# Layer 1's node stage run group by group among layer 0's buckets

## The diff under test

For layer 0 under `is_local`, TensorE runs one step of a node group (transposes, hidden layer, scores) behind each bucket, and ScalarE runs the four copies of each group beside it. The steps use one set of tiles, in a free part of `edge`, and the two PSUM banks of `psR`, which the buckets do not use. VectorE signals every bucket that it has kept, in both layers. Layer 1 then has no node stage of its own under `is_local`. The groups keep their arithmetic; there is one buffer for each tile instead of two.

```diff
--- before.py
+++ after.py
@@ -237,6 +237,10 @@
         q_one_hots = [t.rearrange("p (g n s) -> p g n s", g=WG, n=P) for t in [edge[:, 9 * NC + h * HR_:9 * NC + (h + 1) * HR_] for h in range(4)] + [merge_bf[:, 0:HR_], edge[:, 4 * NC:4 * NC + HR_]]]
         iota_rows = y_edge[:, :, :, :].rearrange("p h k d -> p (h k d)").bitcast(i16)[:, 0:P * WIN].rearrange("p (n s) -> p n s", s=WIN)
 
+
+        beside = edge[:, 9 * NC + 4 * HR_:15 * NC].bitcast(f32)
+        x_beside, hT_beside, rT_beside = beside[:, 0:GH * D], beside[0:D, GH * D:GH * D + GH * P], beside[:, GH * D + GH * P:GH * D + 2 * GH * P]
+
         X = [work, cur]
         Y = [cur, work]
 
@@ -736,12 +740,34 @@
                         hidden(p_, u)
                         if not isinstance(p_, int) or p_ * GP + u > 0:
                             keep_ab(p_, u - 1)
-                act.wait_ge(x_piece_ready, L * PIECES + 1)
-                stage(0, 0)
-                stage(0, 1)
-                transposed(0, 0)
-                steps(act, 0, PIECES, node_piece)
-                keep_ab(PIECES - 1, GP - 1)
+                def node_stage():
+                    act.wait_ge(x_piece_ready, L * PIECES + 1)
+                    stage(0, 0)
+                    stage(0, 1)
+                    transposed(0, 0)
+                    steps(act, 0, PIECES, node_piece)
+                    keep_ab(PIECES - 1, GP - 1)
+                if L == 0:
+                    node_stage()
+                else:
+                    with act.If(is_local):
+                        act.nop()
+                    with act.Else():
+                        node_stage()
+
+                def node_beside(g):
+                    n = NG + g
+                    act.wait_ge(bucket_kept, (g + 1) * GH)
+                    wait(act, group_transposed, n)
+                    act.activation(x_beside, cur[:, bass.ds(g * (GH * D), GH * D)], ACT.Copy).then_inc(group_staged, 1)
+                    act.wait_ge(group_transposed, n + 1)
+                    wait(act, hidden_multiplied, n)
+                    act.activation(hT_beside, psR[0:D, 0, 0:GH * P], ACT.Copy).then_inc(hT_ready, 1)
+                    act.wait_ge(hidden_multiplied, n + 1)
+                    wait(act, scores_ready, n)
+                    act.activation(rT_beside, psR[:, 1, 0:GH * P], ACT.Relu, bias=bias[1][:, 0:1]).then_inc(rT_ready, 1)
+                    act.wait_ge(scores_ready, n + 1)
+                    act.activation(ab[:, bass.ds(g * GH, GH), :].rearrange("p h t -> p (h t)"), psR[:, 1, GH * P:GH * P + 2 * GH], ACT.Copy).then_inc(scores_kept, 1)
 
                 def odd_hot(p_, v):
                     act.wait_ge(crel_loaded[1], (L * TP + p_ + 1) * 16)
@@ -831,6 +857,8 @@
                     act.wait_ge(row_lane_loaded, 16)
                     steps(act, 0, T // 4, body_local)
                     store_messages(T - 1, 3)
+                    if L == 0:
+                        steps(act, 0, NG, node_beside)
                 with act.Else():
                     steps(act, 0, NS // 4, body)
 
@@ -844,7 +872,7 @@
                     act.dma_start(main[a:b, bass.ds(i * PW, PW)], cur[a:b, bass.ds(i * PW, PW)]).then_inc(output_stored, 16)
             for p_ in range(PIECES):
                 with act.If(is_local):
-                    act.wait_ge(bucket_kept, (p_ + 1) * PH)
+                    act.wait_ge(bucket_kept, HI + (p_ + 1) * PH)
                 with act.Else():
                     act.wait_ge(output_piece_ready, p_ + 1)
                 store_piece(p_)
@@ -1300,10 +1328,7 @@
                         ins = dve.tensor_scalar(to, summed[:, s, :], dinv[:, bass.ds(b, 1)], None, ALU.mult)
                     else:
                         ins = dve.scalar_tensor_tensor(to, summed[:, s, :], dinv[:, bass.ds(b, 1)], to, ALU.mult, ALU.add)
-                    if L == 1:
-                        ins.then_inc(bucket_kept, 1)
-                    elif isinstance(b, int) and b == HI - 1:
-                        ins.then_inc(x_piece_ready, PIECES)
+                    ins.then_inc(bucket_kept, 1)
 
                 def buckets(i):
                     for s in range(SLOTS):
@@ -1509,14 +1534,17 @@
                         pe.matmul(psG[:, 2 + slot(u), 0:GH * P], W[L][:, :], hT[slot(u)], start=True, stop=True).then_inc(hidden_multiplied, 1)
                         if not isinstance(p_, int) or p_ * GP + u > 0:
                             scores(p_, u - 1)
-                if L == 1:
+                def node_stage():
+                    transposes(0, 0)
+                    steps(pe, 0, PIECES, node_piece)
+                    scores(PIECES - 1, GP - 1)
+                if L == 0:
+                    node_stage()
+                else:
                     with pe.If(is_local):
                         pe.wait_ge(bucket_reduced, HI)
                     with pe.Else():
-                        pe.nop()
-                transposes(0, 0)
-                steps(pe, 0, PIECES, node_piece)
-                scores(PIECES - 1, GP - 1)
+                        node_stage()
 
 
                 pe.wait_ge(parts_ready, L + 1)
@@ -1611,6 +1639,26 @@
                                                 y_window[:, h, m * D:(m + 1) * D], start=m == 0, stop=m == 2)
                         ins.then_inc(y_taken, 1)
 
+                def node_beside(g, step):
+                    n = NG + g
+                    if step == 0:
+                        wait(pe, hT_ready, n)
+                        pe.wait_ge(group_staged, n + 1)
+                        pe.nop(nofuse=True)
+                        for b in range(GH):
+                            ins = pe.transpose(psR[0:D, 0, b * P:(b + 1) * P], x_beside[:, b * D:(b + 1) * D], ident[:, :])
+                        ins.then_inc(group_transposed, 1)
+                    elif step == 1:
+                        pe.wait_ge(hT_ready, n + 1)
+                        wait(pe, rT_ready, n)
+                        pe.matmul(psR[:, 1, 0:GH * P], W[1][:, :], hT_beside, start=True, stop=True).then_inc(hidden_multiplied, 1)
+                    else:
+                        pe.wait_ge(rT_ready, n + 1)
+                        wait(pe, scores_kept, n)
+                        for b in range(GH):
+                            ins = pe.matmul(psR[:, 1, GH * P + 2 * b:GH * P + 2 * b + 2], rT_beside[:, b * P:(b + 1) * P], att[1][:, :], start=True, stop=True)
+                        ins.then_inc(scores_ready, 1)
+
                 def sum_buckets(i):
                     for slot_ in range(SLOTS):
                         if isinstance(i, int) and i * SLOTS + slot_ >= HI:
@@ -1622,6 +1670,9 @@
                             ins = pe.matmul(psG[:, slot_, 0:MW], q_one_hots[slot_][:, r // WIN, :, r % WIN], windows[slot_][:, r, 0:MW],
                                             start=r == 0, stop=r == WG * WIN - 1)
                         ins.then_inc(bucket_summed, 1)
+
+                        if L == 0 and (slot_ >= GH or not isinstance(i, int) or i > 0):
+                            node_beside(i * (SLOTS // GH) - 1 + slot_ // GH, slot_ % GH)
 
                 def body(i):
                     for h in range(2):
@@ -1636,6 +1687,9 @@
                     steps(pe, 0, T // 2, spread_y)
                     pe.wait_ge(scaled_ready, (L + 1) * T)
                     steps(pe, 0, HI // SLOTS + 1, sum_buckets)
+                    if L == 0:
+                        for step in range(3):
+                            node_beside(NG - 1, step)
                 with pe.Else():
                     steps(pe, 0, NS // 2, body)
```

## What the kernel has to compute

```python
def _denoise_gcn_layer(x, row, col, noise, nbW, nbb, selfW, selfb, attW, attb):
    f1 = x[row]
    f2 = x[col]
    h1 = jax.nn.relu(f1 @ nbW + nbb)
    h2 = jax.nn.relu(f2 @ selfW + selfb)
    log_alpha = jnp.concatenate([h1, h2], axis=1) @ attW + attb
    u = jnp.clip(noise, EPS_NOISE, 1.0 - EPS_NOISE)
    gate = jax.nn.sigmoid(jnp.log(u) - jnp.log1p(-u) + log_alpha)
    mask = jnp.clip(gate * (ZETA - GAMMA) + GAMMA, 0.0, 1.0)[:, 0]
    rowsum = jax.ops.segment_sum(mask, row, num_segments=N_NODES) + EPS_DEG
    d_inv_sqrt = jnp.clip(rowsum ** (-0.5), 0.0, 10.0)
    vals = mask * d_inv_sqrt[row] * d_inv_sqrt[col]
    msg = vals[:, None] * f2
    return jax.ops.segment_sum(msg, row, num_segments=N_NODES)
x1 = _denoise_gcn_layer(x0, ...)   # weights of layer 0
x2 = _denoise_gcn_layer(x1, ...)   # weights of layer 1
```

## Where the time went without the edit

| | before |
| --- | --- |
| time, median of 3 runs | 6101.76 us (6094.67 to 6112.36) |
| the profiled execution | 6092.52 us, span 6090.7 us |
| mean granted TensorE clock | 0.684 |
| busy: TensorE / VectorE / ScalarE / GpSimd | 4148.6 / 5120.7 / 2501.2 / 1389.0 us |
| mean DMA rate | 184 GB/s |

### Profiler output for the unedited kernel

One profiled execution on the slowest core, in us unless ns is written; L12 is line 12 of the kernel. 1 busy time (PEld: TensorE's weight loads), 2 busy tenths in 40 slices (PEclk: granted clock), 3 DMA queues, 4 the chain that ended last, 5 costly groups with the idle time before them and its releaser, 6 DMA issues. The chain is left out here.

```text
span 6090.7 us, 161651 instructions
## 1 busy us (share of the span) xinstructions
PE 4148.6 (68%) x56330; PEld 3706.6 (61%) x56330; DVE 5120.7 (84%) x10244; ACT 2501.2 (41%) x5126; POOL 1389.0 (23%) x1562
## 2 busy tenths in 40 slices
PE   3777777776597888835554666888888355554666
PEld 2666666665456888825443666558888344444565
DVE  8999999999446999989998777229999799997776
ACT  2666656564134555425554000245555155551000
POOL 0000000000002333300000888303333100004887
PEclk9777777776555555566776999755555577777999
DMA  3000000000136777569997898336767499997888
GB/s 71 0 0 0 0 0 0 0 0 1 14 12 215 232 233 232 192 218 331 329 330 280 298 310 299 113 101 231 234 230 232 143 317 330 330 330 267 310 313 282
DMA packets 428686, 1120.74 MB, mean 184 GB/s; under 512 B 206962, under 2 KB 212707, under 8 KB 428023
## 3 DMA queue, kind: packets, MB, share of 16 engines
q1 hardware_dynamic: 316700, 549.97, 29.3%
q0 software_dynamic: 65856, 316.89, 15.1%
q10 hardware_dynamic: 46036, 252.74, 10.9%
HBM read 873.65 MB, written 279.36 MB: 189 GB/s over the span
## 5 line engine op out<-in xcount | busy, mean ns | idle before, releaser
L1610 PE MATMUL psG<-y_window,area 128*128 128x64 bf16 x14976 | 675.1, 218 | 774.4 <-DVE area L1256 620.4
L1610 PEld LDWEIGHTS psG<-y_window,area 128*128 128x128 bf16 x14976 | 631.3, 115 | 818.4 <-issue 504.5
L586 POOL DMA_INDIRECT work<-msg_d,widx x396 | 584.0, 1475 | 1643.4 <-issue 1605.7
L642 ACT ACTIVATE work<-iota,work 128x149 bf16<-128x149 f32 x2496 | 789.0, 406 | 0.0
L1429 PE MATMUL psG<-area,work 128*128 128x112 bf16 x2496 | 550.8, 390 | 338.0 <-DVE area L978 338.0
L1622 PE MATMUL psG<-work,edge 128*128 128x192 bf16 x4752 | 483.2, 263 | 306.9 <-DVE edge L1290 306.9
L1622 PEld LDWEIGHTS psG<-work,edge 128*128 128x128 bf16 x4752 | 448.0, 147 | 341.5 <-DVE edge L1290 259.9
L1429 PEld LDWEIGHTS psG<-area,work 128*128 128x128 bf16 x2496 | 357.4, 148 | 486.3 <-issue 341.3
L1422 PE MATMUL psG<-work,merge 128*128 128x148 bf16 x4992 | 546.3, 294 | 68.2 <-ACT work L642 68.2
L1422 PEld LDWEIGHTS psG<-work,merge 128*128 128x128 bf16 x4992 | 529.6, 132 | 90.9 <-issue 66.6
L816 ACT ACTIVATE work<-merge 128x1024 bf16<-128x1024 f32 x312 | 330.1, 1058 | 549.4 <-DVE merge L1266 549.4
(11 more groups left out here) (268 smaller groups left out, 8385.7 us busy)
## 6 DMA issues: line engine op xcount, KB each, us to landing
msg_d<-work ACTq DMA_DIRECT2D x312, 776.0 KB, 4.6
area<-rlo_d SPq DMA_DIRECT2D x312, 512.0 KB, 4.4
merge<-crel_d SPq DMA_DIRECT2D x312, 512.0 KB, 5.0
area<-crelp_d SPq DMA_DIRECT2D x312, 512.0 KB, 5.7
y_window<-y_d SPq DMA_DIRECT2D x312, 48.0 KB, 3.6
y_d<-cur SPq DMA_DIRECT2D x7, 1008.0 KB, 3.8
y_d<-work SPq DMA_DIRECT2D x7, 1008.0 KB, 4.8
work<-msg_d,widx POOLq DMA_INDIRECT x396, 6.2
```

Of the source, the lines that this page charges most:

```text
L586: pool.indirect_dma_start(out=windows[par][:, rows.start:rows.stop, :].rearrange("p s w -> p (s w)"), out_offset=None, in_=msg_d, in_offse ...
L642: ins = act.activation(below[:, h, k, :], iota_all[:, :], ACT.Sign, bias=keyf[:, bass.ds(t * CT + k, 1)], scale=-1.0)
L1610: ins = pe.matmul(psG[:, 2 * h + k // CH, k % CH * D:(k % CH + 1) * D], col_one_hots[:, h, k * P:(k + 1) * P], y_window[:, h, m * D:(m + 1 ...
```

## Timing with the edit

The edit saved 3.0% of the run time.

| | before | after |
| --- | --- | --- |
| time, median | 6100.96 us (6094.67 to 6112.36, 4 runs) | 5916.98 us (5913.82 to 5928.33, 4 runs) |
| ratio | | 0.9701, 95% interval 0.9684 to 0.9718 |
| span of the profiled execution | 6090.7 us | 5911.9 us |
| mean granted TensorE clock | 0.684 | 0.684 |
| busy: TensorE / VectorE / ScalarE / GpSimd | 4148.6 / 5120.7 / 2501.2 / 1389.0 us | 4043.7 / 5120.3 / 2507.6 / 1377.3 us |

The kernel is 184 us faster; the best case that the prediction had priced was 5942 us. In the changed kernel L1649, L1654 and L1659 are the node group's transposes, weight matmuls and score matmuls beside the buckets, L1670 the bucket matmuls.

A forecast was written before the change was run, and what follows sets the result against it. It took a chain through successive stages as the bound, with TensorE's room among the buckets deciding: at clock 0.7, 600 us plus 5 against 515 + 174 = 689, 85 us less. It predicted 6010 us, range 5935 to 6150.

The forecast's parts named there:

- the best case that the prediction had priced: Bucket stage of layer 0 with node work at clock 0.93: 160 us less, kernel near 5942 us.
- the node stage of layer 1 is on the path whole: Layer 1's node stage lies wholly on the end-setting chain; VectorE idles 173.99 us until the last scores are kept.
- one group's chain of about 5 us: Behind the last bucket of layer 0, only one node group's chain is left, about 5 us.
- TensorE has room among the buckets at full clock: In layer 0's bucket stage, three buckets and a group need about 8.5 us of TensorE at full clock, 14.6 at half.
- something else allows only 10.5 us for three buckets: In layer 0's bucket stage, VectorE and the window loads allow 10.5 us, so node work is free at full clock.
- More TensorE work will lower the clock: Node work in layer 0's bucket stage lowers TensorE's clock from 0.93 to something near the sort's, about 0.7.
- 12.2 us of three buckets and a group: Layer 0's bucket stage at clock 0.7: about 12.2 us per three buckets, 600 us for 49 groups.
- the 1 us of seams: Estimated extra TensorE time, some 1 us per three buckets and a node group in layer 0's bucket stage.
- The way to slower that it named: Gapless TensorE in layer 0's buckets locks at 0.50: 769 us replace 689, ending at 6182 us; chance of slower 0.21.
- 3.65 us for a bucket at half clock: TensorE's time for one bucket at half clock, 5.88 - 2.23 = 3.65 us, against 2.23 at full clock.

## Looking back

### Why the prediction was wrong

The prediction said: the node stage of layer 1 is on the path whole, 174 us, and all but one group's chain of about 5 us leaves it. That held. The wait of VectorE for the scores went from 173.99 to 4.45 us.

It said that TensorE has room among the buckets at full clock, because something else allows only 10.5 us for three buckets. The room was there: three buckets took 525.7/49 = 10.7 us before, and TensorE was idle for 169.3 us of the stage. What sets that pace it had half right. It named VectorE and the loads of the messages. VectorE was busy for 386 of the 525.7 us and waited 93 us for the gathered data; the gathers fill 517 us of the stage, with gaps of at most 0.3 us on GpSimd, which issues them.

**The main cause of the gain is that the node stage, 174 us on the path, went into TensorE's waits in the bucket stage: with it the bucket stage took 526.6 us, without it in the kernel before 525.7 us.** With the same steps run behind the last bucket instead, the kernel took 6233.8 us against 5917.0 and VectorE waited 306.3 us for them. With the steps left out, the bucket stage took 526.2 us and the kernel, 5931.7 us, was no faster. The clock has a part in it too: alone, the node stage kept TensorE busy for 173.0 us at 0.50, more than the 169.3 us that TensorE had idle, while among the buckets, at 0.97, it raised the busy time by 66 us.

The step that failed was the next: "More TensorE work will lower the clock", to about 0.7 as in the sort. It made 12.2 us of three buckets and a group, 600 us for the stage where 515 stood, and so took 85 us off the gain. Measured: clock 0.97 (it had been 0.93), (526.6 + 4.4)/49 = 10.8 us for three buckets and a group. The prediction had read clock against busy share across stages (76% at 0.71, 89% at 0.50) and had taken the one to be the cause of the other. The two runs on it say no. Each is one execution, but by the sums made ahead of them a fall to half clock would have cost over 300 us in either, and executions of one kernel differ by 10 to 24 us here. With the node matmuls beside the buckets doubled, TensorE was busy 94% of the stage at 0.96 and the kernel took 5926.8 us. With 24 bucket matmuls ahead of each step of the old node stage, TensorE was busy 100% at 1.00, where the stage alone, 100% busy too, had 0.50. The trace of the kernel before had a sign of this that was passed over: in layer 0's message stage TensorE is busy 342 of 731 us at a clock of 0.70, and in the bucket stage, busy 356 of 526 us, it has 0.93. Why the sort, the mask stage and the node stage alone are granted less stays open.

The Trainium skill says in "TensorE: Matmul & The Clock Gate", section "Part 1: The HAM clock gate", that "the default state is throttled, and activity releases the throttle". By that rule the added matmuls could only hold the clock up. The trace agrees in the direction: 0.97 up to the last bucket with the node work beside the buckets, once or doubled, and 0.91 to 0.95 in the four traces without it. The page speaks of how busy TensorE has been; here a stage busy for all of its 166.5 us stayed at 0.50, so busy time in the profile is not by itself what releases the clock, and the measurement decides.

The sum was also loose beside the clock. Its 12.2 us leave out the 1 us of seams that it had named; with them the gain at 0.7 comes to 37 us and not 85. At 0.93 its own numbers stay under the 10.5 us of the other engines, which gives 49 x 10.5 + 5 = 520 us for 689, so 169 us less and not 160, about 5933 us. The lower end of its range, 5935 us, thus lay above its own sum for node work that costs nothing. The way to slower that it named, a clock locked at 0.50 with the buckets held up, did not occur in either run with node work beside the buckets. Its 3.65 us for a bucket at half clock is near what the trace of the kernel before shows elsewhere, 24 bucket matmuls in 3.77 us at a clock of 0.53 (from 3358.78 us).

The gain was also larger than the node stage: 184 us of medians and 178.8 us of spans, against 169.6 us. Of the spans, 10 us are in layer 1's bucket stage, 536.4 us before and 526.4 us after. Nothing in the change touches that stage, and over six traces it took 526.4 to 537.7 us for the same work: 536.4 us with the node work left out, 537.7 us with it doubled, and the changed kernel has the shortest. GpSimd's time on the gathers moves with it, 433 us before and 423 us after. So these 10 us are of the size by which the stage differs anyway and are not to be counted as worth of the change; why the gathers took less time in that execution is not known.

### What to carry to other kernels

Where one engine waits for others all through a stage, a later stage whose inputs the first one produces bit by bit can be run one step at a time in those waits. Look at what paces the stage (here the gathers), count the idle time of the engine that gets the work (here 169 us of TensorE), and put one short step behind each unit of work, so that no step waits for its copy (in the changed kernel only the last group's steps did, 0.6 to 0.8 us each).

Do not read the granted clock as a price of load. Here it was higher for the same node work among the bucket matmuls than alone, so the work's busy time alone, 173 us, was no guide to what it costs in the other place, 66 us. It does not follow that matmuls should be added for the sake of the clock: with 72 unused bucket matmuls per group the node stage ran at 1.00 and took 392 us instead of 174.

### What the runs showed of the hardware that was not expected

- TensorE busy without a gap was granted 0.50 for 166.5 us with the node stage's matmuls alone (all of them fp32), and 1.00 for 385.5 us with 24 bf16 matmuls of 192 columns ahead of each step of the same work. Behind the bucket matmuls the stage alone began at 1.00 (3869.5 to 3877.5 us) and then fell to 0.50 while TensorE stayed busy (3877.5 to 4044 us).
- A node group alone costs 3.55 us; with 72 bucket matmuls among its steps, at full clock, it adds about 1.3 us. In the bucket stage of the changed kernel 528 node matmuls raised TensorE's busy time by 66 us only, 48 groups at 1.4 us, though their own rows add up to 107.1 us for 49 groups (45.1 + 37.0 + 25.0). The busy times of the rows overlap, and the bucket matmuls took less: their busy time fell from 357.7 us (241.6 + 59.9 + 56.2) to 339.3 us (229.4 + 56.2 + 53.7).
- The same 49 groups cost 0.9 us in the bucket stage and 4.45 us behind it (the stage itself differs by up to 10 us between traces without them), 174 us on their own with two sets of tiles, and 306 us in a serial chain with one set.
- The same bucket stage with the same work took 525.7 to 535.7 us in layer 0 (four traces without node work beside it) and 526.4 to 537.7 us in layer 1 (six traces), and GpSimd's time on the gathers moved with it (423 to 434 us in layer 1).
